# Attention and one-expert FFN on one core: score and maximum passes in twelve clusters of three instead of eighteen pairs, and the last row normalised on chip

## The chip, the cores and the metric

The kernel runs on one core of a Trainium2 chip. The metric is the device time of one execution in microseconds (us), median of the runs. TensorE is called PE, VectorE DVE, ScalarE ACT, GpSimd POOL and SyncE SP. SP only issues transfers here, and so does ACT for a few. SBUF is the on-chip memory that all engines read; PSUM is the memory into which PE writes its products.

## The reference, cut to what matters

The input is 16 rows (batch elements) of 512 tokens with 128 features. Each row is layer-normalised; attention with 16 heads of 8 features is computed causally with rotary positions; a router picks one of 8 experts for the whole row; and the row, its attention output and its expert's output are added.

```
xn = _layernorm(x, axis=-1)
x = x + attn(xn, w_qkv, w_out) + ffn(xn, Wr, br, W1, b1, W2, b2)
# attn:
qkv = x @ w_qkv
q, k = _apply_rope(q, cos, sin), _apply_rope(k, cos, sin)
scores = einsum('bhqd,bhkd->bhqk', q, k) * scale      # causal mask, softmax
out = einsum('bhqk,bhkd->bhqd', attn, v) @ w_out
# ffn:
top1 = argmax(einsum('bh,he->be', x.mean(axis=1), Wr) + br)
h = relu(einsum('bnh,bhf->bnf', x, W1[top1]) + b1[top1])
out = einsum('bnf,bfh->bnh', h, W2[top1]) + b2[top1]
```

## The kernel before, in words

The rows go through a pipeline that is written out by hand. Step `b` (from -3 to 16) works on several rows at once: the probabilities of row b, the score maxima of row b+1, the rotary projections of row b+2, the layer norm and router of row b+3, the output of row b-1. `has(off)` says whether row b+off exists. Each engine has its own instruction list in program order and waits on semaphores; nothing reorders the lists.

The scores of a row are 18 chunks (two halves of 8 heads, 9 chunks each) of 128 partitions by 1024 columns. Each chunk is computed twice. `max_scores` (line 680, after a mask product in line 671) computes it for row b+1 only to find the block maxima, which DVE takes (`block_maxima`, line 848). `scores` (line 643) computes it for row b with the negated maxima as three more rows of the operand, so that ACT can apply the exponential straight from PSUM (`exp`, line 522). Both use a ring of three PSUM buffers, `ring_ps`, in the order s0, m0, s1, m1 and so on: chunk s_k may be written when the block maxima of m_(k-2) are taken, m_k when s_(k-1) is exponentiated.

A step has 18 slots. In slot k, PE computes s_k and m_k, then one part of the product of probabilities and values (`pv`, line 697), then one piece of other work (`misc`): a rotary projection or a quarter of the first FFN product (three matmuls each, lines 715 to 717), the second FFN product of 128 tokens (line 771), the values (line 742), the transposition of x (line 800), the transposition of the row maxima (line 707), the router (line 807) or the output projection (line 790). All of these share one PSUM bank, `misc_ps`, so each waits until the one before is read out.

POOL zeroes the upper triangles of the probabilities (`mask_group`, line 447), and adds and splits the rotated q and k: each is written as a sum of three bf16 parts, by turns on ACT (`part`, line 564) and POOL (`rotate` line 455, `rest` line 460, `last_part` line 465).

SP's list has a chain that matters here. The parts of q and k go to DRAM (`write_parts`, line 318, two transfers each) and come back repeated and rearranged as the stacks `q_stack` and `k_stack` that PE reads (`load_stack`, lines 334 and 335, 12 transfers for half the heads). The negated maxima go into `q_stack` by six small transfers (`load_m_rows`, line 344). The first score chunk of a row's half waits for all of these. Half 0 of row b+2 (stack) and of row b+1 (maxima) is loaded near the end of step b; half 1 of row b+1 at its start.

The products with the values leave PSUM through SBUF to DRAM, since the denominators have to be spread over partitions: written (line 538), gathered (lines 353 and 354), inverted on DVE (line 924), written, spread (line 548) and multiplied (`normalise`, line 928) before the output projection.

## Time and profile before

| | us |
|---|---|
| median of 3 runs (663.98 to 666.82) | 666.16 |
| the profiled execution | 670.81 |
| its span, first to last instruction | 668.8 |
| one row in the steady part | 36.83 |
| PE busy in the span | 590.9 |
| DVE busy in the span | 519.2 |

The span is what the rows of the trace add up to; the 2.0 us beside it lie before and after. The profiled execution is 0.7% above the median. In the steady part the rows repeat with the same period, so the walk through one of them is a walk through all.

### The profile page before, as it was taken

To read this page: it belongs to the slowest core of one execution; us is meant where nothing else is said; L and a number is where in the kernel's file an instruction comes from. 1 tells how busy PE (TensorE), PEld (TensorE's weight loads), DVE (VectorE), ACT (ScalarE), POOL (GpSimd) and SP (SyncE) were. 2 spreads that over 40 slices of the span, in tenths; PEclk is the share of its full clock that TensorE was granted. 3 is DMA by queue.
4 is the path that set the end of the run, shared out by engine and by line. 5 is a ranking of instruction groups with operands and counts; after the bars stand their busy time and mean duration, and the time that the engine had idled before them with its cause. 6 is when DMAs were issued, how large, how long until landed. Compare 5 with 4: busy or idle time off the path is not lost.

```text
span 668.8 us, 23323 instructions
## 1 busy us (share of the span) xinstructions
PE 590.9 (88%) x9056; PEld 331.5 (50%) x9056; DVE 519.2 (78%) x1089; ACT 424.4 (63%) x546; POOL 392.9 (59%) x682
## 2 busy tenths in 40 slices
PE   1378899999999999999999999999999999989861
PEld 0235455464646555554646465555546464646321
DVE  4559767888898888888888988888888888787401
ACT  1212466767767676767677676777677776766760
POOL 5332464866676674848666766748486656643460
PEclk9759589999999999999999999999999999999895
DMA  2443323445454445445454545454454545441222
GB/s 77 115 130 84 106 57 107 135 124 163 118 150 126 140 133 148 119 125 148 117 142 147 149 124 152 122 149 119 127 147 111 154 140 135 121 127 39 69 81 67
DMA packets 90886, 80.94 MB, mean 121 GB/s; under 512 B 26511, under 2 KB 74127, under 8 KB 90767
## 3 DMA queue, kind: packets, MB, share of 16 engines
q1 hardware_dynamic: 81562, 66.35, 36.8%
q10 hardware_dynamic: 9216, 13.11, 5.6%
q8 instruction: 73, 1.20, 0.8%
q14 instruction: 35, 0.28, 0.1%
HBM read 52.96 MB, written 25.69 MB: 118 GB/s over the span
## 4 chain that ended last, share of the span: by engine, by line
PE 72%; DVE 14%; ACT 5%; issue 4%; DMA 2%; SPq 1%; POOL 1%; ACTq 0%; POOLq 0%
PE pv_ps L697 20%; PE ring_ps L643 10%; PE misc_ps L771 10%; PE misc_ps L715 7%; PE ring_ps L680 7%; DVE block_max L848 6%; PE misc_ps L717 4%; PE misc_ps L716 4%; DVE rope_b L887 3%; PE misc_ps L742 3%; PE misc_ps L790 3%; PE ring_ps L671 2%; ACT hT L553 2%; ACT probs L522 2%; PE misc_ps L800 1%
## 5 line engine op out<-in xcount | busy, mean ns | idle before, releaser
L848 DVE TENSOR_REDUCE block_max<-ring_ps 128x16 f32<-128x1024 f32 x288 | 348.7, 1214 | 48.9 <-PE ring_ps L680 48.7
L522 ACT ACTIVATE probs<-ring_ps 128x1024 f32<-128x1024 f32 x288 | 293.1, 1024 | 122.0 <-PE ring_ps L643 120.7
L447 POOL TENSOR_SCALAR_AFFINE_SELECT probs<-probs 64x256 f32<-64x256 f32 x512 | 203.4, 414 | 135.6 <-ACT probs L522 111.8
L697 PE MATMUL pv_ps<-probs,v_pad 128*32 128x512 f32 (+7 forms) x2048 | 159.4, 418 | 2.9 <-POOL probs L447 1.5
L643 PE MATMUL ring_ps<-q_stack,k_stack 51*64 51x512 bf16 (+7 forms) x2048 | 119.7, 299 | 3.1 <-ACT probs L522 2.2
L680 PE MATMUL ring_ps<-k_stack,q_stack 48*64 48x512 bf16 (+7 forms) x2048 | 116.0, 289 | 0.0
L697 PEld LDWEIGHTS pv_ps<-probs,v_pad 128*32 128x32 f32 x2048 | 50.5, 109 | 74.1 <-issue 56.9
L771 PE MATMUL misc_ps<-w_sb,hT 128*128 128x128 f32 x512 | 74.1, 288 | 2.7 <-ACT hT L553 2.7
L643 PEld LDWEIGHTS ring_ps<-q_stack,k_stack 51*64 51x64 bf16 x2048 | 40.0, 105 | 70.8 <-issue 57.0
L553 ACT ACTIVATE hT<-misc_ps,b_sb 128x512 f32<-128x512 f32 x64 | 44.0, 688 | 48.2 <-PE misc_ps L717 48.2
L455 POOL TENSOR_TENSOR rope_a<-rope_a,rope_b 128x512 f32<-128x512 f32 x31 | 39.6, 1278 | 58.7 <-DVE rope_b L887 58.7
L671 PE MATMUL ring_ps<-mask 64*64 64x128 bf16 (+1 forms) x1152 | 66.4, 219 | 6.7 <-issue 2.4
L771 PEld LDWEIGHTS misc_ps<-w_sb,hT 128*128 128x128 f32 x512 | 61.9, 191 | 17.5 <-issue 10.5
L680 PEld LDWEIGHTS ring_ps<-k_stack,q_stack 48*64 48x64 bf16 x2048 | 48.8, 110 | 4.7 <-issue 0.2
L671 PEld LDWEIGHTS ring_ps<-mask 64*64 64x64 bf16 x1152 | 35.5, 107 | 30.0 <-issue 20.2
L460 POOL TENSOR_TENSOR rope_b<-rope_a,parts 128x512 f32<-128x512 f32 x31 | 36.0, 1163 | 20.2 <-ACT parts L564 18.3
L465 POOL TENSOR_TENSOR parts<-rope_b,parts 128x512 bf16<-128x512 f32 x31 | 36.0, 1161 | 12.1 <-ACT parts L564 10.0
L715 PE MATMUL misc_ps<-xnT_hi,w_rope_hi 128*128 128x512 f32 x60 | 32.3, 538 | 9.2 <-DVE rope_a L887 6.1
L715 PE MATMUL misc_ps<-xnT_hi,w_hi 128*128 128x512 f32 x64 | 33.4, 522 | 5.7 <-DVE m_rest L873 4.9
L946 DVE TENSOR_SCALAR x_in<-x_in,mean_var,rstd 128x128 f32<-128x128 f32 x64 | 20.9, 405 | 21.0 <-POOL rstd L482 21.0
L564 ACT ACTIVATE parts<-rope_a 128x512 bf16<-128x512 f32 x32 | 20.0, 626 | 20.2 <-POOL rope_a L455 20.2
L500 POOL TENSOR_TENSOR xnT_lo<-xnT,xnT_hi 128x512 fp32r<-128x512 f32 x16 | 20.5, 1280 | 19.2 <-ACT xnT_hi L614 19.1
(72 smaller groups left out, 635.9 us busy)
## 6 DMA issues: line engine op xcount, KB each, us to landing
w_sb<-in_L_ffn_W_dram SPq DMA_DIRECT2D x32, 256.0 KB, 2.9
pv_dram<-pv_sb ACTq DMA_DIRECT2D x32, 256.0 KB, 3.7
q_parts_dram<-parts SPq DMA_DIRECT2D x32, 192.0 KB, 3.1
k_parts_dram<-parts SPq DMA_DIRECT2D x32, 192.0 KB, 2.7
k_stack<-k_parts_dram SPq DMA_DIRECT2D x64, 96.0 KB
q_stack<-q_parts_dram SPq DMA_DIRECT2D x64, 96.0 KB
x_in<-in_L_attn_x_dram SPq DMA_DIRECT2D x16, 256.0 KB, 4.3
k_stack<-k_parts_dram SPq DMA_DIRECT2D x64, 64.0 KB
```

The lines of the kernel that those rows point to most:

```text
L447: pool.affine_select(out=view, in_=view, compare_op=ALU.is_ge, fill=0.0, base=0, pattern=[[0, view.shape[1]], [1, KB]], channel_multiplier ...
L455: pool.tensor_tensor(rope_a[:, qk, :], rope_a[:, qk, :], rope_b[:, qk, :], ALU.add)\
L460: pool.tensor_tensor(rope_b[:, qk, :], rope_a[:, qk, :], parts[:, qk, 0, :], ALU.subtract)\
L522: nc.scalar.activation(probs[:, k % 9, :], scores_buf(k)[:, :], ACT.Exp, scale=SCALE)\
L553: nc.scalar.activation(hT[:, c, :], misc_ps[:, :], ACT.Relu, bias=b1_sb[1 - par][:, c:c + 1])\
L643: last = nc.tensor.matmul(scores_buf(k)[64 * r:64 * r + 64, BANK * g + col:BANK * g + col + S - KB * j], k_stack[par][heads, c + KB * j:c ...
L671: nc.tensor.matmul(ps[64 * r:64 * r + 64, diag[0]:diag[-1] + 1:step, :], mask[rows_g, 0, 0:KB], mask[rows_g, 1, 0:n * KB].rearrange("k (a ...
L680: last = nc.tensor.matmul(max_buf(k)[64 * r:64 * r + 64, BANK * g + col:BANK * g + col + width], q_stack[1 - par][heads, c + width - KB:c ...
L697: last = nc.tensor.matmul(pv_ps[32 * p:32 * p + 32, KB * j:S], v_pad[par][:, j, PH * half + p, :], probs[:, ch, col:col + S - KB * j], sta ...
L715: nc.tensor.matmul(ps, w_hi, xnT_hi[par][:, :], start=True, stop=False)
L771: last = nc.tensor.matmul(misc_ps[:, 128 * t:128 * t + 128], hT[:, c, 128 * t:128 * t + 128], w2_sb[1 - par][:, c, :], start=(c == 0), sto ...
L848: nc.vector.tensor_reduce(block_max[:, k // 9, k % 9, :], max_buf(k)[:, :].rearrange("q (a c) -> q a c", c=KB), AX.X, ALU.max).then_inc(bl ...
```

## The change

Score and maximum passes are taken three at a time. Twelve clusters hold the 36 passes of a step: an even cluster c has s, m, s, an odd one m, s, m; the order of the passes and the ring stay as they were. Behind each cluster comes a gap with one part of `pv` and one piece of other work. Below, "cluster c" or "gap c" is number c of a step, from 0 to 11, and T6 is the time at which cluster 6 begins.

What else moves:
- The second FFN product is in one gap (6) instead of four slots. The first two quarters of the first FFN product are computed one step earlier (gaps 8 and 11).
- The transposed row maxima and the router's scores go to `pv_ps` instead of `misc_ps`; the first `pv` part of a half waits until they are read.
- `normalise` goes from DVE to POOL (gap 8).
- Each of q and k has its own semaphores for "written to DRAM". SP writes q, loads the six q pieces of the stack, writes k, fetches two blocks of x, and then loads the six k pieces. The block of x for the layer norm is fetched one step earlier, and the expert's weights after the output store.
- POOL's `last_part` of q stands behind `rest` of k.
- The last row skips DRAM: its products with the values are transposed back to tokens on PE (`turn`), inverted and multiplied there by DVE (`normalise_last`), transposed again (`turn_back`) and copied.

```diff
+    GAPS = 12
+    def cluster(c):
+        k = 3 * (c // 2)
+        return [("s", k), ("m", k), ("s", k + 1)] if c % 2 == 0 else [("m", k + 1), ("s", k + 2), ("m", k + 2)]
+    GROUP_GAP = {1: (0, 0), 2: (0, 1), 3: (0, 2), 4: (0, 3), 5: (0, 4),
+                 6: (1, 0), 8: (1, 1), 9: (1, 2), 10: (1, 3), 11: (1, 4)}
...
+    PV_GAP = {3: (0, 0, 0), 4: (0, 0, 1), 5: (0, 0, 2), 6: (0, 0, 3), 7: (0, 0, 4),
+              9: (0, 1, 0), 10: (0, 1, 1), 11: (0, 1, 2), 0: (-1, 1, 3), 1: (-1, 1, 4)}
...
         @block.sync
...
+            def load_stack(b, off, half, par, last_use, qk):
+                if later(last_use):
+                    sp.wait_ge(scores_done, last_use)
+                sp.wait_ge(parts_written[qk][half], at(16, b, off, 15))
...
             def step(b, par, has):
...
+                if has(2):
+                    write_parts(b, 0)
+                    load_stack(b, 2, 0, par, at(SLOTS, b, 0, 8), 0)
+                    write_parts(b, 1)
+                if has(0):
...
+                    sp.dma_start(x_res[:, :, :], x_v[row(b, 0), :, :, :]).then_inc(res_loaded, 16)
+                if has(4):
+                    sp.wait_ge(xnT_ps_done, at(1, b, 3, 0))
+                    sp.dma_start(x_in[:, :, :], x_v[row(b, 4), :, :, :]).then_inc(x_loaded, 16)
                 if has(2):
-                    for qk in range(2):
-                        write_parts(b, qk)
-                if has(2):
-                    load_stack(b, 2, 0, par, at(SLOTS, b, 0, 8))
+                    load_stack(b, 2, 0, par, at(SLOTS, b, 0, 8), 1)
                 if has(1):
                     load_m_rows(b, 1, 0, 1 - par)
...
         @block.gpsimd
...
+                    if c == 6 and has(2):
+                        if b != -2:
+                            rest(b, 1)
+                        last_part(b, 0)
+                        if b != -2:
+                            last_part(b, 1)
+                    if c in GROUP_GAP and has(0):
+                        mask_group(b, *GROUP_GAP[c])
...
+                    if c == 8 and has(-1) and b != B:
+                        normalise(b)
...
         @block.scalar
...
+                    if c == 6 and has(2):
+                        part(b, 1, 0)
...
+                    if has(0):
+                        for k in chunks("s", c):
+                            exp(b, k)
...
+                    if c == 5:
+                        if has(-1) and b != B:
+                            write_recips(b)
+                        if has(1):
+                            copy_v(b, par)
...
         @block.tensor
...
+            def turn(half):
+                pe.wait_ge(pv_copied, 2 * B - 1 + half)
+                pe.wait_ge(exp_done, SLOTS * B - 2)
+                for t in range(TT):
+                    last = nc.tensor.transpose(tokens_ps[half][:, 128 * t:128 * t + 128],
+                                               pv_sb[:, half, 128 * t:128 * t + 128], ident[:, :])
+                last.then_inc(turned, 1)
...
+            def step(b, par, has):
+                for c in range(GAPS):
+                    for what, k in cluster(c):
+                        if what == "s" and has(0):
+                            scores(b, par, k, has)
+                        if what == "m" and has(1):
+                            max_scores(b, par, k, has)
+                    if c in PV_GAP and has(PV_GAP[c][0]):
+                        off, half, i = PV_GAP[c]
+                        pv(b, off, par if off == 0 else 1 - par, half, i)
+                    misc(b, par, c, has)
+                    if c == 11 and b == B - 1:
+                        turn(0)
+                    if c == 1 and b == B:
+                        turn(1)
+                        turn_back()
...
         @block.vector
...
+            def normalise_last(half):
...
+                nc.vector.reciprocal(of_half, heads[:, :, :, 1, 0]).then_inc(last_recip, 1)
+                dve.wait_ge(last_recip, half + 1)
+                nc.vector.tensor_tensor(x_in[:, :, 64 * half:64 * half + 64].rearrange("n t (h d) -> n t h d", d=DH),
+                                        heads[:, :, :, 0, :], of_half.unsqueeze(3).to_broadcast([128, TT, 8, DH]),
+                                        ALU.mult).then_inc(last_attn, 1)
...
+                    if c == 10:
+                        if has(3):
+                            for i in range(4 if b == -3 else 1):
+                                rope(b, 3, i)
+                            top_expert(b)
+                        if has(4):
+                            ln_stats(b, 4)
```

**PE, the first passes of a step.** Before, slot 0: L643 are the scores, L671 and L680 the mask and maximum products, L697 `pv`, L715 to L717 a rotary projection.

```order
L643 MATMUL ring_ps<-q_stack,k_stack 64x512 x4
L671 MATMUL ring_ps<-mask 64x64 x4
L680 MATMUL ring_ps<-k_stack,q_stack 64x512 x4
L697 MATMUL pv_ps<-probs,v_pad 32x320 x4
L697 MATMUL pv_ps<-probs,v_pad 32x192 x4
L715 MATMUL misc_ps<-xnT_hi,w_rope_hi 128x512
L716 MATMUL misc_ps<-xnT_lo,w_rope_hi 128x512
L717 MATMUL misc_ps<-xnT_hi,w_rope_lo 128x512
```

The change at the same place, cluster 0, gap 0 and the head of cluster 1, where L689 are the scores, L717 and L726 the mask and maximum products, L751 `pv` and L787 to L789 the projection:

```order
L689 MATMUL ring_ps<-q_stack,k_stack 64x512 x4
L717 MATMUL ring_ps<-mask 64x64 x4
L726 MATMUL ring_ps<-k_stack,q_stack 64x512 x4
L689 MATMUL ring_ps<-q_stack,k_stack 64x512 x4
L751 MATMUL pv_ps<-probs,v_pad 32x320 x4
L751 MATMUL pv_ps<-probs,v_pad 32x192 x4
L787 MATMUL misc_ps<-xnT_hi,w_rope_hi 128x512
L788 MATMUL misc_ps<-xnT_lo,w_rope_hi 128x512
L789 MATMUL misc_ps<-xnT_hi,w_rope_lo 128x512
L717 MATMUL ring_ps<-mask 64x64 x4
L726 MATMUL ring_ps<-k_stack,q_stack 64x512 x4
```

The second score pass now stands ahead of the other work, and the next maximum pass follows the other work directly.

**SP, between the write of the parts and the maxima.** Before (the three pairs of loads stand there twice):

```order
L318 DMA q_parts_dram<-parts 64x3x512 x2
L318 DMA k_parts_dram<-parts 64x3x512 x2
L334 DMA k_stack<-k_parts_dram 24x1x2048
L335 DMA q_stack<-q_parts_dram 24x1x2048
L334 DMA k_stack<-k_parts_dram 16x1x2048
L335 DMA q_stack<-q_parts_dram 16x1x2048
L334 DMA k_stack<-k_parts_dram 8x2048
L335 DMA q_stack<-q_parts_dram 8x2048
...
L344 DMA q_stack<-m_parts 2x16x64 x6
```

The change, where L332 are the writes, L347 and L351 the loads, L358 the maxima (each three loads stand there twice):

```order
L332 DMA q_parts_dram<-parts 64x3x512 x2
L347 DMA q_stack<-q_parts_dram 24x1x2048
L347 DMA q_stack<-q_parts_dram 16x1x2048
L347 DMA q_stack<-q_parts_dram 8x2048
...
L332 DMA k_parts_dram<-parts 64x3x512 x2
L406 DMA x_res<-in_L_attn_x_dram 128x4x128
L409 DMA x_in<-in_L_attn_x_dram 128x4x128
L351 DMA k_stack<-k_parts_dram 24x1x2048
L351 DMA k_stack<-k_parts_dram 16x1x2048
L351 DMA k_stack<-k_parts_dram 8x2048
...
L358 DMA q_stack<-m_parts 2x16x64 x6
```

The write of k moved behind the six q loads, and the two fetches of x came between that write and the six k loads.

**POOL, the splitting of q and k.** Before, from `rest` of q and `rotate` of k to `last_part` of k (L447 are the triangles, L482 the layer norm's deviations):

```order
L460 TENSOR_TENSOR rope_b<-rope_a,parts 128x512
L455 TENSOR_TENSOR rope_a<-rope_a,rope_b 128x512
L447 AFFINE_SELECT probs<-probs 64x4x64 x4
L465 TENSOR_TENSOR parts<-rope_b,parts 128x512
L447 AFFINE_SELECT probs<-probs 64x4x64 x4
L460 TENSOR_TENSOR rope_b<-rope_a,parts 128x512
L482 TENSOR_TENSOR rstd<-var_eps,minus_half 128x4
L447 AFFINE_SELECT probs<-probs 64x4x64 x4
L465 TENSOR_TENSOR parts<-rope_b,parts 128x512
```

The change, from `rotate` of k (L495) on, where L500 is `rest` of k and L505 are `last_part` of q and of k:

```order
L495 TENSOR_TENSOR rope_a<-rope_a,rope_b 128x512
L478 TENSOR_TENSOR rstd<-var_eps,minus_half 128x4
L462 AFFINE_SELECT probs<-probs 64x4x64 x2
L500 TENSOR_TENSOR rope_b<-rope_a,parts 128x512
L505 TENSOR_TENSOR parts<-rope_b,parts 128x512 x2
L462 AFFINE_SELECT probs<-probs 64x4x64 x2
L482 TENSOR_TENSOR w_lo<-w_sb,w_hi 128x512
```

The last part of q moved from ahead of `rest` of k to behind it, next to the last part of k.

## Rows read from the trace of the kernel before

**Rows 1.** The page: busy time of the engines, share of the span, instructions.

```profile
PE 590.9 (88%) x9056; PEld 331.5 (50%) x9056; DVE 519.2 (78%) x1089; ACT 424.4 (63%) x546; POOL 392.9 (59%) x682
```

**Rows 2.** Windows: stretch, length, busy us per engine, granted clock, DMA share, GB/s.

```profile
183.34:220.17 36.83, 35.59 (x567) 20.14 (x567) 31.79 (x67) 26.39 (x35) 24.34 (x42) 1.00 0.48 135
630.00:650.00 20.00, 15.56 (x224) 6.05 (x216) 2.00 (x3) 14.01 (x16) 13.36 (x31) 0.91 0.24 72
```

**Rows 3.** Timeline of PE, slots 4 and 5 of one row: start, length, what.

```profile
196.77 0.41 PE L643 MATMUL ring_ps<-q_stack,k_stack 51*64 51x384 bf16 x8
...
197.07 0.39 PE L680 MATMUL ring_ps<-k_stack,q_stack 48*64 48x384 bf16 x8
197.39 1.06 PE L697 MATMUL pv_ps<-probs,v_pad 128*32 128x512 f32 x8
198.39 0.51 PE L715 MATMUL misc_ps<-xnT_hi,w_hi 128*128 128x512 f32 x1
...
199.29 0.41 PE L643 MATMUL ring_ps<-q_stack,k_stack 51*64 51x320 bf16 x8
```

**Rows 4.** Timeline of PE where a score pass follows a maximum pass directly.

```profile
109.59 0.39 PE L680 MATMUL ring_ps<-k_stack,q_stack 48*64 48x320 bf16 x8
109.81 0.39 PE L643 MATMUL ring_ps<-q_stack,k_stack 51*64 51x256 bf16 x8
```

**Rows 5.** Timeline of PE, slot 13: half a pv part, then the values.

```profile
213.89 0.64 PE L697 MATMUL pv_ps<-probs,v_pad 128*32 128x256 f32 x8
214.46 1.15 PE L742 MATMUL misc_ps<-wqkv_sb,xnT 128*64 128x64 f32 x32
215.54 0.41 PE L643 MATMUL ring_ps<-q_stack,k_stack 51*64 51x384 bf16 x8
```

**Rows 6.** Timeline of SP's queue: issue start, issue length, what.

```profile
67.74 3.32 SPq L344 DMA_DIRECT2D q_stack<-m_parts  x6
...
317.50 1.23 SPq L318 DMA_DIRECT2D k_parts_dram<-parts  x2
320.32 0.75 SPq L334 DMA_DIRECT2D k_stack<-k_parts_dram  x1
...
327.73 3.32 SPq L344 DMA_DIRECT2D q_stack<-m_parts  x6
```

**Rows 7.** Timeline of PE: first score pass of rows 0 and 7.

```profile
72.25 0.64 PE L643 MATMUL ring_ps<-q_stack,k_stack 51*64 51x512 bf16 x4 [0.81 <-issue]
...
334.20 0.41 PE L643 MATMUL ring_ps<-q_stack,k_stack 51*64 51x512 bf16 x4
```

**Rows 8.** Timeline of DVE: rotary product, block maxima, layer norm statistics.

```profile
297.48 0.69 DVE L887 TENSOR_TENSOR rope_a<-misc_ps,cosT 128x512 f32<-128x512 f32 x1 [0.52 <-PE misc_ps L717]
298.09 1.22 DVE L848 TENSOR_REDUCE block_max<-ring_ps 128x16 f32<-128x1024 f32 x1
...
306.85 2.39 DVE L848 TENSOR_REDUCE block_max<-ring_ps 128x16 f32<-128x1024 f32 x2
309.16 0.86 DVE L933 BATCH_NORM_STATS2 stats<-x_in 128x6 f32<-128x128 f32 x4
```

**Rows 9.** Lines: groups with count, busy us, mean ns, idle before and releaser.

```profile
L465 POOL TENSOR_TENSOR parts<-rope_b,parts 128x512 bf16<-128x512 f32 x31 | 36.0, 1161 | 12.1 <-ACT parts L564 10.0
L564 ACT ACTIVATE parts<-rope_a 128x512 bf16<-128x512 f32 x32 | 20.0, 626 | 20.2 <-POOL rope_a L455 20.2
L590 ACT ACTIVATE v_pad<-misc_ps 64x512 f32<-64x512 f32 x32 | 18.9, 592 | 14.8 <-PE misc_ps L742 14.4
L800 PE MATMUL misc_ps<-ident,x_in 128*128 128x128 f32 x64 | 11.4, 304 | 19.3 <-DVE x_in L946 18.4 <-ACT v_pad L590 1.0
```

**Rows 10.** The chain that ended last, its end: start, us, what.

```profile
650.43 1.98 DMA pv_dram<-pv_sb
...
663.29 2.06 PE misc_ps L790 x8
```

**Rows 11.** Timeline of PE near the end, a pv part at the lower clock.

```profile
631.85 1.93 PE L697 MATMUL pv_ps<-probs,v_pad 128*32 128x448 f32 x16 [0.92 <-POOL probs L447]
```

More of the change, by code:

```diff
@@ L126, in later @@
         return not isinstance(value, int) or value > 0
-    def projections(b, k):
-        if k == 17:
-            return [(3, i) for i in range(4)] if b == -3 else [(3, 0)]
-        return [(2, k + 1)] if k <= 2 and b != -2 else []
     def value(eng, v):
@@ L240, in layernorm_attention_moe_kernel @@
         part2_done = sem("part2_done")
-        parts_written = [sem(f"parts_written{h}") for h in range(2)]
+        parts_written = [[sem(f"{qk}_written{h}") for h in range(2)] for qk in "qk"]
         stack_loaded = [sem(f"stack_loaded{h}") for h in range(2)]
@@ L279, in max_buf @@
             return ring_ps[(2 * k + 1) % 3]
+        tokens_ps = [ring_ps[0][:, BANK * half:BANK * half + BANK] for half in range(2)]
+        attn_ps = ring_ps[1][:, 0:BANK]
         block = ctx.enter_context(nc.Block())
@@ L377, in step @@
             def step(b, par, has):
-                if has(3) and b != -3:
-                    sp.wait_ge(xnT_ps_done, at(1, b, 2, 0))
-                    sp.dma_start(x_in[:, :, :], x_v[row(b, 3), :, :, :]).then_inc(x_loaded, 16)
                 if has(1):
-                    load_stack(b, 1, 1, 1 - par, at(SLOTS, b, -1, 17))
-                if has(-1):
+                    for qk in range(2):
+                        load_stack(b, 1, 1, 1 - par, at(SLOTS, b, -1, 17), qk)
+                if has(-1) and b != B:
                     gather(b, -1)
@@ new lines, in step @@
+                    if c == 5 and has(2) and b != -2:
+                        rotate(b, 1)
+                    if c == 5 and has(3):
+                        deviations(b)
+                    if c == 6 and has(2):
[6 more added lines that the diff above has]
+                        mask_group(b, *GROUP_GAP[c])
@@ L691, in pv @@
                         pe.wait_ge(pv_copied, v)
+                    if half == 0:
+                        pe.wait_ge(m_split, at(8, b, 0, 5))
+                    else:
+                        if later(v := at(8, b, 1, 1)):
+                            pe.wait_ge(m_split, v)
+                        if later(v := at(1, b, 3, 0)):
+                            pe.wait_ge(route_done, v)
                 pe.wait_ge(masked, at(N_MASK, b, off, masked_after(half, i) - 1))
@@ new lines, in transpose_x, with score_experts @@
+            def transpose_x(b):
+                pe.wait_ge(xn_done, at(TT, b, 3, TT - 1))
+                for t in range(TT):
+                    last = nc.tensor.transpose(misc_ps[:, 128 * t:128 * t + 128], x_in[:, t, :], ident[:, :])
+                last.then_inc(xnT_ps_done, 1)
+            def score_experts(b):
+                if b == -3:
+                    pe.wait_ge(const_loaded, CONSTS)
+                elif b == -2:
+                    pe.wait_ge(route_done, at(1, b, 2, 0))
+                pe.wait_ge(xnT_done, at(1, b, 3, 0))
+                nc.tensor.matmul(pv_ps[ROUTE:ROUTE + 1, 0:E], x_sum[:, :], wr_sb[:, :], start=True, stop=True)\
+                  .then_inc(route_ps_done, 1)
@@ L810, in step @@
-            def step(b, par, has):
-                for k in range(SLOTS):
-                    if has(0):
-                        scores(b, par, k, has)
-                    if has(1):
-                        max_scores(b, par, k, has)
-                    if k in PV_SLOT and has(PV_SLOT[k][0]):
-                        off, half, i = PV_SLOT[k]
-                        pv(b, off, par if off == 0 else 1 - par, half, i)
-                    misc(b, par, k, has)
+                        pe.wait_ge(relu_done, at(FC, b, 2, 0))
```

538 lines of the change are left out of this document (291 added, 247 removed).

## The prediction

> **What bounds the kernel now.** I read the page first: PE is busy 88% of the span, DVE 78%, POOL 59% [rows 1]. An average hides the stages, so the windows come next: the steady row takes 36.83 us at full granted clock, and PE is busy for 35.59 of them, DVE for 31.79, POOL for 24.34 [rows 2]. So PE sets the pace, with 1.24 us of waits per row, and DVE is next, 5 us behind. Then PE's timeline, to see what a switch between kinds of product costs. From a score pass to the maximum pass behind it is 0.30, from the maximum pass to a `pv` part 0.32, from a whole `pv` part to an FFN or rotary product 1.00, from that to the next score pass 0.90 [rows 3]. Where a score pass follows a maximum pass directly it is 0.22 [rows 4]: leaving the small tiles for another kind costs 0.10. Half a `pv` part takes 0.57, the values 1.08 [rows 5].
>
> What the page doesn't show is how close SP's list is to being late. In one row the write of the k parts is issued at 317.50, the stack loads begin at 320.32 (2.82 later: the wait for the write to land), the six transfers of maxima at 327.73 [rows 6]. Row 0 shows how long those take to arrive when PE waits for nothing else: issued from 67.74, score pass at 72.25, after a wait, so 4.51 [rows 6, 7]. In the steady row they are there at 332.24, and PE wants them at 334.20 [rows 7]. The chain that decides when a row may begin has 2.0 us to spare.
>
> **What the change does to PE's list.** Eighteen slots left the small tiles 18 times, now 12: 6 x 0.10 = 0.6 less. The second FFN product enters and leaves once instead of four times; a crossing at each end as above is 0.2, so 0.6 less (0 to 0.6). With all waits gone a row is 36.83 - 1.24 - 1.2 = 34.4. That is the floor, if nobody is late.
>
> **What DVE makes of it.** In a cluster all three buffers of the ring are filled at once, so the second score pass of an even cluster needs the second block maximum of the odd cluster before. DVE can't begin those two maxima before it has read the rotary product that ended the even gap, which is finished as the odd cluster begins: 0.1 hand-over + 0.61 for the rotary product + 2.39 for two maxima + 0.1 = 3.2 after the odd cluster's start [rows 8]. The passes cost 18 x 0.62 - 0.6 = 10.6 a row, 0.88 a cluster, and the second score pass comes 0.52 (0.30 + 0.22) into one. PE is there 0.88 + 0.57 + 0.90 + 0.52 = 2.9 after the start of cluster 1: it waits 0.3. Behind cluster 3, which has a whole `pv` part, PE comes at 3.3, but DVE is then still behind from splitting the maxima: 0.3 again. Gap 7 is short (half a `pv` part and four transposes): 0.5. In gap 11 the statistics of the layer norm (0.86) and the choice of the expert stand between rotary product and maxima [rows 8]: 3.2 + 0.86 + 0.4 against 3.3, so 1.1. The output product in gap 9 waits some 0.4 for POOL, which now normalises behind four triangle cuts. Together 0.6 up to cluster 6 and 2.0 behind it: 37.0 per row, and the 1.2 won are eaten. ACT has no such loop that is longer; its exponentials and the ReLU of a gap fit in the waits. DVE's own multiplication (moved to POOL) and the new banks for maxima and router cost nothing while POOL and DVE have the slack of [rows 2]; without that cover they are in the 0.4 above.
>
> **What SP makes of it.** T6 is the sum of six clusters (5.3), gaps 0 to 5 with four whole `pv` parts and a half one (4.6), five products of three matmuls (4.5), the values (1.1), the transposed maxima (0.25): 15.7, with DVE's 0.6 16.3. The values are read out by ACT only then, in two copies of 0.59; behind them in ACT's list is the first part of k (0.63); POOL's `rest` of k waits for that, and the last part of q, which is what SP waits for, is queued behind `rest` (1.16 each, the same shape) [rows 9]. With 0.1 of hand-overs before the first and 0.1 after: 0.1 + 1.18 + 0.63 + 2.32 = 4.2. So q is split at 16.3 + 4.2 = 20.5 of the row. That is about where k was split before (317.50 is 20.1 after that row's first score pass, 334.20 - 36.83 = 297.37). From there the old chain was 2.82 + 7.41 (twelve loads) + 4.51 = 14.7. The new one waits for two landings one after the other, since the write of k is issued behind the six q loads: 2.82 + 2.82 + 7.41 + 4.51 = 17.6. The two fetches of x fit into the second wait. The maxima arrive at 20.5 + 17.6 = 38.1, I take 38.0 since the hand-overs are rounded up. PE, at 37.0 or earlier, waits in front of score pass 0. That wait gives DVE the time that it lacked in gap 11, so the two don't add: the row is 38.0, 1.2 longer than before. Queued behind that score pass is all of PE's next row. Bounds: a landing behind other transfers is up to some 1.2 longer (the issue time of two writes [rows 6]), a hand-over or T6 up to 0.7 shorter: 37.3 to 39.2 per row.
>
> The Trainium skill speaks against this too, in "DMA: Bandwidth & Descriptors", section "Anatomy of one DMA": a transfer has a fixed cost of about 2.0 us, most of it the wait for the confirmation of the write, whatever its size, so two in series pay it twice. By its formula a write of 192 KB takes 2.45 (an estimate from that page, whose fit is for GpSimd's queue) against the 2.82 of the row, and the row would be 37.3.
>
> **The ends.** Start-up: the parts of row 0 and of row 1 pass the same chain before row 0 can begin, 2.8 longer each, and step 0 once more, at low clock, 2.3: +8 (5 to 10). Steps 1 to 13: 13 x 1.17 = +15.2. Step 14 has no next row but one: before it saved four products of three matmuls (33.2), now six, and has no chain: 34.4 - 5.4 + 0.8 = 29.8, so -3.4. The end: from the transfer at 650.43 to the output product at 663.29 are 12.9 us of DRAM traffic [rows 10]. In their place come two sets of four transposes (at most 4 x 0.304 each [rows 9]; 1.2 each), three DVE operations (at most 0.69 each [rows 8]; 1.4 in all, since two are half as wide), five hand-overs: 4.1. That is -8.8. Sum: 8 + 15.2 - 3.4 - 8.8 = +11.0 on a span of 668.8. The profiled execution (670.81) is 0.7% above the median of the runs, so I add the 11 to the median: 666.16 + 11 = 677.
>
> **The rivals.** (a) *The clusters do what they are for*: parts and maxima arrive in time and DVE keeps ahead, the row is 34.4. For it: DVE and POOL have slack on average. Against: each loop above is made of rows. 13 x -2.4 - 3.4 - 8.8 + 3 = -41: 625. (b) *SP's chain isn't the bound*, because q is split 1.1 earlier than I think, from which point DVE's loops set 37.0: 13 x 0.17 + 3 - 3.4 - 8.8 = -7: 659, faster. (c) *Landings are shorter* than in [rows 6], the row 37.3: 13 x 0.47 + 6 - 3.4 - 8.8 = 0: 666, no change. (d) *PE's clock falls in the wait* before score pass 0. For it: near the end, after a wait of 0.92 on top of others, a `pv` part takes 1.93 [rows 11] instead of 1.00, in a stretch with a granted clock of 0.91 [rows 2], the lower level (1.2 GHz) for part of it. Against: in the steady rows the clock stays at full through waits up to 0.5, and the rest of the row is dense. If 3 us of the work ahead of T6 run at half speed, T6 and with it the whole chain are 3 later: 13 x 3 more, 716. By "TensorE: Matmul & The Clock Gate", section "The HAM clock gate", of the Trainium skill the low clock is the default that only activity lifts; no row here shows a single wait of 1 to 2 us in dense work.
>
> **How the numbers follow.** Half a per cent (3.3 us) is about what a measurement of this kernel can tell from no change. The forecast has 0.55, with its own range of 667 to 692; (a) 0.10, (b) 0.12, (c) 0.12, (d) 0.11. Faster: (a), (b) and a little of the forecast's lower end, 0.24. Same: (c) and the forecast's low end, 0.14. Slower: 0.62. The range leaves out (a) and most of (d): 654 to 704.
>
> **What the profile after would show.** The steady period of PE's first score pass is 38.0, with a wait of 1 to 2 us right before it, put down to the small transfers of maxima, and PE busy less than 35 of it. SP's list shows two waits of about 2.8, one behind each write of parts, and its six maxima issued 17.6 - 4.5 = 13 after the write of q. POOL's last part of q ends some 20.5 into the row. Smaller waits for block maxima stand before the second score pass in clusters 2, 4 and 8; the one in cluster 0 is gone. Row 0 begins near 78 instead of 72.25. The end, from last `pv` part to output product, takes 4 to 5. I'm wrong if the wait before score pass 0 isn't there, or if the q parts are written well before 20 of the row; wrong in size if a landing is far from 2.8 or the clock of the windows isn't 1.00.

## The result, and the profile after

The changed kernel takes 735.22 us (median of 4 runs, 733.24 to 736.52), the kernel before 665.91 beside it. The ratio is 1.104, with a 95% interval of 1.101 to 1.108. The profiled execution has a span of 733.3 us, 64.5 more than that of the kernel before. The medians are 69.3 apart, since the profiled execution of the kernel before was 4.9 above its median. The forecast was 677, and 704 at most.

First the page of the kernel after, the busy time of the engines (of before: [rows 1]):

```profile
PE 602.3 (82%) x9068; PEld 338.1 (46%) x9068; DVE 536.7 (73%) x1077; ACT 421.2 (57%) x546; POOL 416.2 (57%) x697
```

PE is still the busiest engine, but idle for 131 us of the span instead of 78, and busy 11.4 us longer. It has twelve transposes more, worth 1.9; otherwise the same products ran slower. The windows show where: first one row, then that row's first 4.27 us, what follows up to its tenth score pass (the first pass of cluster 6, so T6), and the first half of another row (columns as in [rows 2]):

```profile
245.87:287.04 41.17, 36.23 (x566) 20.50 (x567) 33.22 (x66) 26.13 (x34) 25.91 (x43) 0.96 0.43 121
...
245.87:250.14 4.27, 4.27 (x35) 1.78 (x35) 1.85 (x9) 1.94 (x2) 0.00 (x0) 0.60 0.71 182
250.14:263.63 13.49, 13.31 (x246) 7.13 (x245) 12.43 (x21) 9.63 (x12) 9.23 (x18) 1.00 0.37 106
...
202.48:221.56 19.08, 18.67 (x279) 9.36 (x279) 14.49 (x30) 11.55 (x14) 9.45 (x18) 0.84 0.42 116
```

This row lasts 41.17 instead of 36.83, and its granted clock is full except in the first 4.27 us, where it is 0.60. Its T6 is 17.76. The row from 202.48 stays at the low clock for longer, and its T6 is 19.08; one more row is like it. The mean from row 1 to row 14 is 41.6. Now PE's waits over the whole span (line, what was waited for, us in all, times, longest):

```profile
PE ring_ps L689 <- DMA q_stack<-m_parts: 51.1, 13, 4.8
PE misc_ps L825 <- DVE x_in L1066: 15.4, 2, 8.1
PE misc_ps L840 <- POOL numer L491: 11.4, 15, 3.1
PE ring_ps L689 <- DVE block_max L963: 11.0, 32, 0.6
PE ring_ps L689 <- issue: 10.7, 5, 5.0
```

The largest is the score pass (L689) waiting for the small transfers of maxima, 51.1 us in 13 rows: 3.9 each, in the place that the forecast named. The waits for block maxima are small. PE's timeline around one such wait:

```profile
264.60 1.07 PE L751 MATMUL pv_ps<-probs,v_pad 128*32 128x320 f32 x16
...
283.02 0.40 PE L789 MATMUL misc_ps<-xnT_hi,w_lo 128*128 128x512 f32 x1
287.04 0.64 PE L689 MATMUL ring_ps<-q_stack,k_stack 51*64 51x512 bf16 x4 [3.63 <-DMA q_stack<-m_parts]
...
288.52 1.93 PE L751 MATMUL pv_ps<-probs,v_pad 128*32 128x320 f32 x16
```

Behind the idle 3.63 us a `pv` part takes 1.93; the same shape took 1.07 in the middle of the row before. The clock comes back before the next cluster. What released that score pass is SP's list in the same row (columns as in [rows 6]), and in POOL's timeline the two last parts that it waits for:

```profile
268.14 1.32 SPq L332 DMA_DIRECT2D q_parts_dram<-parts  x2
270.98 3.90 SPq L347 DMA_DIRECT2D q_stack<-q_parts_dram  x6
274.93 1.29 SPq L332 DMA_DIRECT2D k_parts_dram<-parts  x2
276.26 0.87 SPq L406 DMA_DIRECT2D x_res<-in_L_attn_x_dram  x1
277.18 0.78 SPq L409 DMA_DIRECT2D x_in<-in_L_attn_x_dram  x1
278.61 3.86 SPq L351 DMA_DIRECT2D k_stack<-k_parts_dram  x6
282.52 3.31 SPq L358 DMA_DIRECT2D q_stack<-m_parts  x6
```

```profile
265.78 1.16 POOL L500 TENSOR_TENSOR rope_b<-rope_a,parts 128x512 f32<-128x512 f32 x1 [0.29 <-ACT parts L611]
266.89 2.52 POOL L505 TENSOR_TENSOR parts<-rope_b,parts 128x512 bf16<-128x512 f32 x2
```

The last part of q and that of k leave POOL one behind the other, the second at 269.41. The k write is issued only at 274.93, behind the six q loads. From there it is 3.68 to the k loads, 3.91 for them, and 4.52 until PE starts.

**Where the 64.5 us went.** Starts of first score passes: row 0 at 78.52 (before 72.25), row 1 at 118.56 (113.22), row 14 at 659.52 (591.29), row 15 at 694.99 (624.80). So row 0 starts 6.3 later, the step from it gains 0.9, the thirteen steps from row 1 to row 14 lose 62.9 (4.8 each), the next loses 2.0, and the last, to the end of the span, gains 5.7. Rows 1 and 14 on PE's timeline, before and after:

```profile
113.22 0.41 PE L643 MATMUL ring_ps<-q_stack,k_stack 51*64 51x512 bf16 x4
...
591.29 0.41 PE L643 MATMUL ring_ps<-q_stack,k_stack 51*64 51x512 bf16 x4
```

```profile
118.56 0.41 PE L689 MATMUL ring_ps<-q_stack,k_stack 51*64 51x512 bf16 x4 [3.69 <-DMA q_stack<-m_parts]
...
659.52 0.64 PE L689 MATMUL ring_ps<-q_stack,k_stack 51*64 51x512 bf16 x4 [4.95 <-issue]
```

The end of the chain, where [rows 10] had 12.9 us of DRAM traffic:

```profile
723.95 0.61 ACT pv_sb L561
...
725.69 0.44 DVE x_in L1047
...
727.77 2.06 PE misc_ps L840 x8
```

The last `pv` part ends at 723.93, and the output product starts 3.8 later.

### The profile page after: what moved, and what is told of

It is laid out like the page before. It is cut to its first block and busy times, and to the rows that moved or that the text cites. A ratio compares the mean times of both kernels' runs of the same rounds, so it can differ in the third digit from the quotient of the medians.

```text
span 733.3 us, 23369 instructions
## 1 busy us (share of the span) xinstructions
PE 602.3 (82%) x9068; PEld 338.1 (46%) x9068; DVE 536.7 (73%) x1077; ACT 421.2 (57%) x546; POOL 416.2 (57%) x697
## 5 line engine op out<-in xcount | busy, mean ns | idle before, releaser
L963 DVE TENSOR_REDUCE block_max<-ring_ps 128x16 f32<-128x1024 f32 x288 | 341.1, 1214 | 69.6 <-PE ring_ps L726 68.6
L552 ACT ACTIVATE probs<-ring_ps 128x1024 f32<-128x1024 f32 x288 | 284.0, 1023 | 186.0 <-PE ring_ps L689 184.8
L689 PE MATMUL ring_ps<-q_stack,k_stack 51*64 51x512 bf16 (+7 forms) x2048 | 123.5, 305 | 73.4 <-DMA q_stack<-m_parts 51.1
L751 PE MATMUL pv_ps<-probs,v_pad 128*32 128x512 f32 (+7 forms) x2048 | 170.9, 444 | 1.4 <-POOL probs L462 0.8
L726 PE MATMUL ring_ps<-k_stack,q_stack 48*64 48x512 bf16 (+7 forms) x2048 | 119.8, 297 | 0.0
L495 POOL TENSOR_TENSOR rope_a<-rope_a,rope_b 128x512 f32<-128x512 f32 x31 | 39.7, 1279 | 135.3 <-DVE rope_b L1002 133.4
L689 PEld LDWEIGHTS ring_ps<-q_stack,k_stack 51*64 51x64 bf16 x2048 | 50.8, 109 | 122.2 <-issue 114.0
L751 PEld LDWEIGHTS pv_ps<-probs,v_pad 128*32 128x32 f32 x2048 | 53.1, 114 | 85.5 <-issue 75.6
L717 PE MATMUL ring_ps<-mask 64*64 64x128 bf16 (+1 forms) x1152 | 69.5, 228 | 4.0 <-issue 3.2
L807 PE MATMUL misc_ps<-w_sb,hT 128*128 128x128 f32 x512 | 61.4, 278 | 1.0 <-ACT v_pad L593 1.0
L717 PEld LDWEIGHTS ring_ps<-mask 64*64 64x64 bf16 x1152 | 35.3, 108 | 48.4 <-issue 40.2
L726 PEld LDWEIGHTS ring_ps<-k_stack,q_stack 48*64 48x64 bf16 x2048 | 50.3, 112 | 3.1 <-issue 0.2
L1066 DVE TENSOR_SCALAR x_in<-x_in,mean_var,rstd 128x128 f32<-128x128 f32 x64 | 50.6, 865 | 1.2 <-POOL rstd L478 1.2
L500 POOL TENSOR_TENSOR rope_b<-rope_a,parts 128x512 f32<-128x512 f32 x31 | 36.0, 1161 | 11.2 <-ACT parts L611 9.2
L1002 DVE TENSOR_TENSOR rope_b<-misc_ps,sinT 128x512 f32<-128x512 f32 x30 | 20.8, 692 | 29.3 <-PE misc_ps L789 29.2
L505 POOL TENSOR_TENSOR parts<-rope_b,parts 128x512 bf16<-128x512 f32 x31 | 37.4, 1208 | 1.5
L787 PE MATMUL misc_ps<-xnT_hi,w_rope_hi 128*128 128x512 f32 x60 | 32.6, 543 | 6.4 <-POOL xnT_lo L486 4.7
L1002 DVE TENSOR_TENSOR rope_a<-misc_ps,cosT 128x512 f32<-128x512 f32 x30 | 20.5, 684 | 20.9 <-PE misc_ps L789 20.9
L787 PE MATMUL misc_ps<-xnT_hi,w_hi 128*128 128x512 f32 x64 | 34.1, 533 | 1.9 <-DVE rope_a L1002 1.9
```

Of the source, the lines that this page charges most:

```text
L552: nc.scalar.activation(probs[:, k % 9, :], scores_buf(k)[:, :], ACT.Exp, scale=SCALE)\
L689: last = nc.tensor.matmul(scores_buf(k)[64 * r:64 * r + 64, BANK * g + col:BANK * g + col + S - KB * j], k_stack[par][heads, c + KB * j:c ...
L717: nc.tensor.matmul(ps[64 * r:64 * r + 64, diag[0]:diag[-1] + 1:step, :], mask[rows_g, 0, 0:KB], mask[rows_g, 1, 0:n * KB].rearrange("k (a ...
L726: last = nc.tensor.matmul(max_buf(k)[64 * r:64 * r + 64, BANK * g + col:BANK * g + col + width], q_stack[1 - par][heads, c + width - KB:c ...
L751: last = nc.tensor.matmul(pv_ps[32 * p:32 * p + 32, KB * j:S], v_pad[par][:, j, PH * half + p, :], probs[:, ch, col:col + S - KB * j], sta ...
L787: nc.tensor.matmul(ps, w_hi, xnT_hi[par][:, :], start=True, stop=False)
```

## The experiments

Each ran on one chip beside the kernel before. The theory: SP's list sets the row, because k's write stands behind the loads of q, and the wait that this makes lowers PE's clock. The rivals: q is split too late whatever SP does; DVE's loops set the row; the clock falls for another reason.

**Both writes first** (e1_writes_first). The fetches of x go out of the way; the rest of SP's list stays.

```diff
+                (fetch of x_res)
                 write_parts(b, 0)
+                write_parts(b, 1)
                 load_stack(b, 2, 0, par, at(SLOTS, b, 0, 8), 0)
-                write_parts(b, 1)
-                (fetch of x_res)
                 (fetch of x_in)
                 load_stack(b, 2, 0, par, at(SLOTS, b, 0, 8), 1)
```

> Edit: SP writes the q parts and the k parts one right behind the other, before any stack load; the fetch of x_res stands ahead of both, that of x_in between the q loads and the k loads. Theory (SP's list sets the row, because the k write stands behind the six q loads, and the wait in front of score pass 0 then lowers PE's clock): with the clock at full q is split 20.9 after the row's start, then 2.8 for a landing, 3.9 for the q loads, 0.8 for x_in, 3.9 for the k loads, 4.5 for the maxima: row 36.8 instead of 41.2, total 735 - 14 x 4.4 - 3 = 670 (663 to 677). Rival (the second landing is not what the row waits for; q is simply split too late): the row stays above 40, 725 or more.

Measured: 667.25 us, ratio to the kernel before 0.9995 (0.997 to 1.002): the whole loss is gone. From row 0 (72.56) to row 14 (593.37) a row takes 37.2 on average. SP's list in one of its rows:

```profile
279.76 1.32 SPq L332 DMA_DIRECT2D q_parts_dram<-parts  x2
281.13 1.26 SPq L332 DMA_DIRECT2D k_parts_dram<-parts  x2
282.87 3.96 SPq L347 DMA_DIRECT2D q_stack<-q_parts_dram  x6
286.87 0.41 SPq L409 DMA_DIRECT2D x_in<-in_L_attn_x_dram  x1
287.38 3.83 SPq L351 DMA_DIRECT2D k_stack<-k_parts_dram  x6
291.26 3.34 SPq L358 DMA_DIRECT2D q_stack<-m_parts  x6
```

The k write lands under the q loads. From q's write to the score pass at 295.80 are 16.0 us instead of 18.9, and PE still waits for the maxima in ten rows, 7.7 in all. So the row waited for the second landing: with it out of the chain, the late split of q costs no more than these 7.7 and what the clock adds in one row. The fetch of x_res moved too, but moving both fetches alone (the third experiment) gave nothing that stands out of the noise.

**q split early** (e2_q_early). POOL's list alone is changed.

```diff
+                    if c == 5 and has(2):
+                        last_part(b, 0)
                     if c == 5 and has(2) and b != -2:
                         rotate(b, 1)
...
                             rest(b, 1)
-                        last_part(b, 0)
```

> Edit: POOL makes the last part of q in gap 5, ahead of the addition for k, instead of in gap 6 behind the rest of k; SP's list is unchanged. Theory: q is written and loaded some 5 us earlier, so only k's landing is left in the chain; the maxima arrive 1.5 before PE wants them, the wait and the low clock behind it go: the row is PE's own list with the waits that remain in this trace, 41.2 - 3.6 - 1.4 = 36.1, total 735 - 14 x 5.1 - 3 = 660 (654 to 668). Rival 1 (loops through DVE set 37.0 as soon as SP doesn't): 671. Rival 2 (the clock falls for another reason than the wait): row 37.6, 680.

Measured: 661.25 us, ratio 0.989 (0.985 to 0.994). The profile puts no wait of a score pass down to the maxima any more. One row, and PE's waits in it:

```profile
370.17:407.08 36.91, 34.84 (x566) 20.12 (x567) 31.69 (x67) 26.33 (x35) 25.93 (x44) 1.00 0.47 135
```

```profile
370.17 0.41 PE L690 MATMUL ring_ps<-q_stack,k_stack 51*64 51x512 bf16 x4 [0.29 <-DVE block_max L964]
371.30 0.41 PE L690 MATMUL ring_ps<-q_stack,k_stack 51*64 51x512 bf16 x4 [0.47 <-DVE block_max L964]
376.74 0.41 PE L690 MATMUL ring_ps<-q_stack,k_stack 51*64 51x384 bf16 x8 [0.17 <-DVE block_max L964]
395.96 0.41 PE L690 MATMUL ring_ps<-q_stack,k_stack 51*64 51x384 bf16 x8 [0.44 <-DVE block_max L964]
399.99 1.13 PE L841 MATMUL misc_ps<-w_out_sb,numer 128*128 128x128 f32 x8 [0.61 <-POOL numer L491]
```

The clock is full again, so the wait was what lowered it. The total is where the theory put it, but the row is 36.91 and not 36.1: once SP is out of the way, four waits for DVE (1.37) and one for POOL (0.61) hold it near the 37.0 of rival 1. Without clusters it was 36.83, so what is gained over the kernel before is at the ends.

**The fetches of x elsewhere** (e3_x_elsewhere).

```diff
+                (fetch of x_res)
                 write_parts(b, 0)
                 load_stack(b, 2, 0, par, at(SLOTS, b, 0, 8), 0)
                 write_parts(b, 1)
-                (fetch of x_res, fetch of x_in)
                 load_stack(b, 2, 0, par, at(SLOTS, b, 0, 8), 1)
...
                             copy_xnT(b, par)
+                        if has(4):
+                            (fetch of x_in, on ACT's queue)
```

> Edit: the two fetches of x don't stand in the wait behind the k write any more: x_res ahead of the q write, x_in on ACT's queue in gap 7. Theory (the landing of the k write took 3.6 instead of 2.8 because two fetches of 256 KB ran beside it): k loads begin 2.8 behind the k write, row 0.8 shorter, total 735 - 13 x 0.8 = 724 (720 to 728). Rival (the q loads' own traffic makes that landing long): 3.6 as before, 735.

Measured: 733.36 us, ratio 1.097 (1.091 to 1.103). This expectation failed, and the total is the rival's: with nothing in the wait, the k loads still come 3.48 behind the k write (two rows of SP's list):

```profile
273.60 1.29 SPq L332 DMA_DIRECT2D k_parts_dram<-parts  x2
277.08 3.85 SPq L351 DMA_DIRECT2D k_stack<-k_parts_dram  x6
```

**PE kept busy in the wait** (e4_keep_busy).

```diff
+                if k == 0 and 1 <= b < B - 1:
+                    pe.wait_ge(exp_done, at(SLOTS, b, 0, k - 1))
+                    for n in range(18):
+                        nc.tensor.transpose(max_buf(0)[:, 0:128], cosT[:, 0:128], ident[:, :])
                 if chunk == 0:
                     pe.wait_ge(m_rows_loaded[half], loaded)
```

> Edit: in rows 1 to 14 PE does 18 transposes of a constant table (about 3.0 us, into a score bank that the next maximum pass overwrites) in the wait in front of score pass 0; nothing else is changed and nobody reads them. Theory (the idle wait lowers PE's clock for the first 4 us of the row, which delays the values and with them the whole chain by 1.4): granted clock 1.00 in the row, 39.8 per row, total 735 - 13 x 1.4 = 717 (712 to 722). Rival 1 (the low clock comes from something else, as the passes themselves): 735. Rival 2 (the first 4 us at low clock are hidden, since the chain waits for POOL and ACT): clock up, time 735.

Measured: 716.60 us, ratio 1.071 (1.066 to 1.076): with 18 useless transposes per row the kernel is 18.6 faster. A row that starts behind them and its first 4.27 us, then a row of PE's timeline from the middle of another:

```profile
322.17:361.66 39.49, 36.51 (x584) 22.02 (x584) 32.84 (x66) 26.13 (x34) 25.90 (x43) 1.00 0.44 126
...
322.17:326.44 4.27, 4.27 (x72) 2.06 (x73) 3.32 (x11) 2.79 (x3) 0.69 (x1) 1.00 0.70 183
```

```profile
379.95 0.41 PE L693 MATMUL ring_ps<-q_stack,k_stack 51*64 51x512 bf16 x4 [2.05 <-issue]
```

In 4.27 us at full clock PE starts 72 products of the timeline instead of 35. Where nothing else is late the row is 39.5 (39.8 expected). But from row 1 (119.09) to row 14 (645.93) the mean is 40.5. In seven of the thirteen rows a second wait of 1.1 to 2.4 stands at the tenth score pass, 2.05 here. It wants the maxima of the row's second half, and SP sends those behind the late ones of the first half, four fetches for the expert and twelve stack loads: in that row they are issued from 375.39, and 375.39 + 4.55 = 379.94. In the changed kernel the slow start of the row hid that: in the row from 245.87 they were issued 5.47 before the pass, not 4.55. In one other row, from 281.23, the transposes left a wait of 2.38 and the clock was still low (0.68 over 4.27 us). The part that the thirteen steps don't show, 3.9, is in the steps of rows 14 and 15.

**The pv write later** (e10_pv_later). After the third experiment one other thing was seen to start with the k write: ACT's write of 256 KB to `pv_dram`, at 274.87 in the row above.

```diff
-                    if c == 9 and has(0) and b != B - 1:
+                    if c == 11 and has(0) and b != B - 1:
                         write_pv(b, 0, 0)
```

> Base: the changed kernel. Edit: ACT's write of the first half's pv (256 KB) goes out in gap 11 instead of gap 9, where it started within 0.1 of SP's k write in the trace. Theory (that write is what stretched the landing of the k write from 2.8 to 3.6; without the fetches of x it was still 3.5, and in e2_q_early, where the pv write comes later, it is 2.9): k loads 2.9 behind the k write, row 0.7 shorter, 735 - 13 x 0.7 = 726 (723 to 729). Rival (the six q loads issued just before it stretch it): 3.6 as before, 735.

Measured: 716.84 us, ratio 1.075 (1.070 to 1.079). SP's list in one of its rows:

```profile
268.89 1.28 SPq L332 DMA_DIRECT2D k_parts_dram<-parts  x2
...
271.79 3.86 SPq L351 DMA_DIRECT2D k_stack<-k_parts_dram  x6
```

The loads come 2.90 behind the write, with six q loads ahead of it and both fetches of x beside it. So it was the pv write that stretched the landing. The changed kernel's own rows agree: where its pv write had started 0.8 to 1.3 before the k write (three rows), the k loads came after 2.9 to 3.1. The total fell by 18, below the expected range and twice what the landing alone gives. The wait of PE is shorter too (40.6 in 13 rows instead of 51.1), and four of the rows 1 to 14 start at full clock, the others not. Why those four do was not followed further.

**The end of the last row** (e5_old_tail, then e11_tail_only). On the kernel with q split early, the on-chip normalising is undone; the same is done to the reciprocals, their write and spread, the pv writes and the product:

```diff
-                if has(-1) and b != B:
+                if has(-1):
                     gather(b, -1)
...
-                    if c == 11 and b == B - 1:
-                        turn(0)
-                    if c == 1 and b == B:
-                        turn(1)
-                        turn_back()
```

> Base: the run e2_q_early (POOL makes the last part of q in gap 5; 661 us). Edit on it: the last row's attention output is normalised as in the kernel before, with the write to DRAM, the fetch, the reciprocals, their write and spread, and the product. Theory (the normalising on chip is worth what the last step shows, 44.0 before and 37.4 in e2_q_early): 661 + 6.6 = 668 (665 to 671). Rival (the shorter last step comes from the clusters, not from the normalising): 661 to 663.

Measured: 672.77 us, ratio 1.008 (1.005 to 1.012): 11.5 more, above the expected range. The last step with clusters and the old end is 48.1, not the 44.0 of the kernel before from which the expectation was made. Then the other way round, the on-chip normalising in the kernel before, which keeps its eighteen slots (PE's part of the edit):

```diff
                     misc(b, par, k, has)
+                    if k == 17 and b == B - 1:
+                        turn(0)
+                    if k == 1 and b == B:
+                        turn(1)
+                        turn_back()
```

> Base: the kernel before. Edit: the on-chip normalising of the last row alone, at the ends of slots 17 and 1; no clusters, SP's list as before. Theory (e5_old_tail put the on-chip normalising at 11.5 of the changed kernel's favour): 667 - 11.5 = 655.5 (653 to 658). Rival (the forecast's sum of rows): 667 - 8.8 = 658. Rival (it pays only behind clusters): 664 or more.

Measured: 656.42 us, ratio 0.984 (0.980 to 0.987): 10 faster than the kernel before, and 4.8 faster than the one with clusters and q split early. Its last step, from row 15's first score pass at 619.76 to the end of the span at 653.1, is 33.3. With clusters and q split early it is 37.4, so the rest of the change makes the last step 4 longer. In both pairs of traces the on-chip end itself shortens the last step by 10.7.

**The single waits that hold the row at 36.9.** Three edits on the kernel with q split early, in four runs. Normalising (e6_norm_early) ahead of the masks of gap 8:

```diff
-                    if c == 8 and has(-1) and b != B:
+                    if c == 7 and has(-1) and b != B:
                         normalise(b)
```

> Base: e2_q_early. Edit on it: POOL normalises the attention output of the row before in gap 7 instead of behind the masks of gap 8. Theory (PE's own list and the single waits in it set the row of 36.9; the 0.61 before the output product is one of them and nothing behind it is tight): row 36.3, total 661 - 14 x 0.6 = 653 (650 to 656). Rival (DVE's loop through the ring sets 36.9; PE gets there earlier and waits for block maxima instead): 661.

Measured: 657.76 us, ratio 0.989 (0.982 to 0.996). A row is 36.9 as before: the wait went from the output product to the next product but one, as PE's timeline shows.

```profile
402.55 0.47 PE L788 MATMUL misc_ps<-xnT_hi,w_rope_hi 128*128 128x512 f32 x1 [0.68 <-POOL xnT_lo L486]
```

`xnT_lo` is made by POOL behind the masks of gap 9. The expectation failed, and so did its rival: it is POOL, not DVE, that took the 0.6 back. What it gained over q split early (3.5 us) is at the end: the last step is 34.4 instead of 37.4. There the output product of the row before waits 1.6 for POOL instead of 3.1, and PE's clock stays full (1.00 in the last step instead of 0.87). Statistics ahead of the rotary product (e7_stats_first):

```diff
                     if c == 10:
+                        if has(4):
+                            ln_stats(b, 4)
                         if has(3):
                             for i in range(4 if b == -3 else 1):
                                 rope(b, 3, i)
                             top_expert(b)
-                        if has(4):
-                            ln_stats(b, 4)
```

> Base: e2_q_early. Edit on it: in gap 10 DVE takes the layer norm statistics ahead of the rotary product, in the 1.0 in which it waits for PE there, not behind it. Theory (the statistics stand between the rotary product and the maxima of cluster 11, and the waits of 0.29 and 0.47 in front of the first two score passes of the next row are theirs): both waits go, row 36.2, total 661 - 14 x 0.75 = 651 (648 to 654). Rival (DVE's own work of 31.7 per row and its waits set the row wherever the statistics stand): 661.

Measured: 653.36 us, ratio 0.980 (0.976 to 0.984), a row of 36.2: both waits are gone, as expected. Both edits together (e8_both):

> Both edits of e6_norm_early and e7_stats_first on e2_q_early. Theory (independent waits of PE): row 36.9 - 0.6 - 0.75 = 35.55, total 642 (639 to 647), with SP's maxima 0.1 before PE wants them. Rival 1 (the maxima come too late by then): a wait for them, 645 to 650, and a lower clock. Rival 2 (DVE sets the row): 661.

Measured: 650.62 us, ratio 0.976 (0.971 to 0.980), a row of 36.2 as without the second edit, now with the wait for `xnT_lo` in it: again 0.6 short of what was expected, for the same reason. So POOL's subtraction is moved too (e9_four_edits):

```diff
-                    if c == 9 and has(3):
+                    if c == 8 and has(3):
                         rest_of_xnT(b, par)
```

> Base: e8_both (q's last part in gap 5, the output normalised in gap 7, statistics ahead of the rotary product; 651 us). Edit on it: POOL makes the lower part of the turned tokens in gap 8, ahead of the masks of gap 9, not behind them. Theory (in e8_both the wait of 0.6 only moved from the output product to the rotary product of gap 10, because that operation stood behind masks on POOL): the wait goes, row 36.14 - 0.65 = 35.5, total 651 - 14 x 0.65 = 642 (638 to 645); SP's maxima arrive 0.3 before PE wants them. Rival 1 (the maxima are late then): a wait for them and a lower clock behind it, 646 or more. Rival 2 (DVE's loop takes it back): 651.

Measured: 641.48 us, ratio 0.961 (0.958 to 0.964). One row, and the only waits of PE in it:

```profile
357.60:393.04 35.44, 34.76 (x568) 20.12 (x568) 31.94 (x67) 26.12 (x34) 25.83 (x44) 1.00 0.51 143
```

```profile
363.77 0.41 PE L690 MATMUL ring_ps<-q_stack,k_stack 51*64 51x384 bf16 x8 [0.18 <-DVE block_max L964]
383.00 0.41 PE L690 MATMUL ring_ps<-q_stack,k_stack 51*64 51x384 bf16 x8 [0.44 <-DVE block_max L964]
```

In one other row of this kernel PE waits where rival 1 puts a wait; the profile shows no releaser:

```profile
466.37 0.41 PE L690 MATMUL ring_ps<-q_stack,k_stack 51*64 51x512 bf16 x4 [2.39 <-issue]
```

Both landings ahead of it in SP's list were long, 4.05 and 4.40, and the clock stayed full behind it. This kernel beats the one before by 3.9%, and the one that has only its on-chip end by 15 us.

## Why the prediction was wrong

The direction and the place were right, the time was 58 too short, and the range missed it. Of the 53.5 us by which the span is off (64.5 against 11.0), 47 are the thirteen steps from row 1 to row 14. Both signs that the forecast gave for being wrong in size showed: a landing far from 2.8, and a clock that isn't 1.00.

- **SP's list bounds the row**: right, and shown by the first two experiments. The wait stands where it was forecast, and taking either the second landing or the late split of q out of the chain removes it or nearly so. Row 0's start, forecast near 78, is at 78.5.
- **The failed step is the row's length**, 38.0 taken, 41.2 in the row shown and 41.6 in the mean; bounds of 37.3 to 39.2 didn't hold it. Two terms of its sum are mis-sized above all, T6 and the second landing. By the sum's own terms for the row shown: T6 17.76 instead of 16.3 (263.63 - 245.87), from there to the write of q 4.51 instead of 4.2, the first landing 2.84 as said, the loads 7.86 instead of 7.41, the second landing 3.68 instead of 2.82, the maxima 4.52 as said. These make 41.17.
- **T6 was summed from rows at full clock**, though the forecast put a wait of 1 to 2 us in front of them and named the fall of the clock as rival (d), at 0.11. That rival is part of what happened, and came on top of the forecast's chain, not in its place. Whether the forecast's own wait would have lowered the clock the runs leave open: it fell behind 1.76 in one run and stayed full behind up to 2.8 in others (last section). The waits that came were 3.3 to 5.0. At full clock the 16.3 was right: in two rows of the run with useless products (from 240.94 and from 444.49) T6 is 16.2, so the low clock costs 1.5 or so. The price in (d), 3 us, was too high for most rows and about right for the two with a T6 of 19.1. T6 is at once in the chain that makes the wait, so the wait brings the low clock and the low clock lengthens the row. Keeping PE busy gave back 18.6. That the low clock is the default which activity lifts, as the Trainium skill has it in "TensorE: Matmul & The Clock Gate", section "The HAM clock gate", agrees with the rows: 0.60 behind the wait, 1.00 in the dense rest of the row.
- **The second landing was priced from a row in which no write of another queue ran.** The bound of 1.2 for "behind other transfers" covered its 0.86; the forecast took the lower end. What ran beside it was the pv write, and moving that gave 2.90. By the Trainium skill's "DMA: Bandwidth & Descriptors", section "Anatomy of one DMA", each transfer has a fixed cost, so two in series pay it twice; the trace has both, 2.84 and 3.68, one behind the other. The forecast's estimate of 37.3 for the row by that section was further off than the rows' own sum.
- **DVE's loops, rival (b)**: 37.0 per row and 659 were forecast for the case that SP's chain isn't the bound. With q split early it is 36.91 and 661. The mechanism was right, but that the row came out to a tenth is partly luck: the waits are 2.0 instead of 2.6 (none in cluster 4, 0.8 instead of 1.1 around gap 11), on a row of 34.9 instead of 34.4 without them. The clusters alone win nothing per row, as it said.
- **The floor of 34.4, rival (a)**: not reached. With four edits the row is 35.44, and 34.8 without its two waits.
- **The ends.** The start-up was forecast at +8 and cost 5.4 (6.3 - 0.9): row 0 came as late as said, but step 0 did not get longer. Normalising on chip was forecast at 8.8 and is worth 10 to 11.5. (Its terms add up to 4.3 with hand-overs of 0.1, not 4.1; from the last `pv` part to the output product are 3.8.) But the step of row 14 was forecast 3.4 shorter and is 2.0 longer: it too starts behind a wait and at half clock. With no such wait it is 32.7 (q split early), not the 29.8 of the sum, which let nobody wait. And the last step is 4 longer for the rest of the change, which the forecast didn't have; of these, 2.9 went when POOL's normalising was moved, about half of it the wait and half the clock behind the wait.

## What to carry to other kernels

When a change splits a write and its loads in two, look at what each second transfer is queued behind: here the k parts were ready 1.3 us after the q write was issued and waited 5.5 for the landing of q and for six loads that nobody was short of. A forecast that contains a wait of PE has to price what PE does after it: look for the rows of the trace that follow a wait of that length, and if there are none, carry the low clock in the bounds of the main sum and not only as a rival. And when an operation is moved ahead on a shared engine, ask who was queued behind its old place and its new one; the 0.6 us of POOL needed two moves, not one.

## What the runs showed of the hardware

- Behind an idle PE of 4.5 us the granted clock was 0.60 over 4.27 us and then full. Behind shorter waits it went both ways. In the run with both writes first it was 0.60 behind a wait of 1.76 and full behind one of 1.17; these are the first 4.26 us of two of its rows:

```profile
408.44:412.70 4.26, 4.25 (x39) 1.84 (x39) 1.85 (x9) 1.94 (x2) 0.00 (x0) 0.60 0.74 179
221.84:226.10 4.26, 4.26 (x72) 2.07 (x73) 3.42 (x12) 2.78 (x3) 0.91 (x2) 1.00 0.66 181
```

  In the run with the pv write later it was full behind a wait of 2.79 and 0.60 behind one of 2.82:

```profile
361.01:365.28 4.27, 4.27 (x72) 2.08 (x73) 3.32 (x11) 2.79 (x3) 0.69 (x1) 1.00 0.66 184
280.21:284.48 4.27, 4.27 (x39) 1.85 (x39) 1.85 (x9) 1.94 (x2) 0.00 (x0) 0.60 0.66 179
```

  So the length of this one wait doesn't settle it; what else does was not tested.

- Useless products in a wait made the kernel 2.5% faster (735.22 to 716.60).
- In the changed kernel the loads that wait for a write of 192 KB came 2.8 to 2.9 us behind q's write, and 3.2 to 4.2 behind k's in the ten rows where a write of 256 KB on ACT's queue had started less than 0.3 us before it. With that write moved they came 2.8 to 3.0 behind k's in 15 of 16 rows. It isn't the only thing that delays them: with q split early, where that write comes 4 us later, they came 3.7 to 3.8 behind k's in three rows.
